# Packing the marked rows of streamed tiles on chip with one-hot matmuls, and one ring for stream and gathers

### What does this kernel compute?

```python
a_hat = adj + eye(8192)                     # adj 8192 x 8192, f32
dinv  = sum(a_hat, axis=1) ** -0.5
out   = layernorm(x + (dinv[:, None] * a_hat * dinv[None, :]) @ (x @ W.T + b))   # x 8192 x 128
```

### What was edited?

A window is now four tiles, and every window is one group. The marked rows of each tile get up to 31 of 32 slots by their rank in the tile; every further marked row of the tile goes to the 32nd slot. With a one-hot matrix of 128 x 32 a tile, matmuls into four column tiles of 32 PSUM partitions each pack the window's marked rows of `own_t` as the tiles lie in SBUF (`ps_pack`). VectorE copies the pack, with the 32nd slots set to zero, to `t_store`, and adds the whole pack to the column sums, so VectorE and TensorE no longer read all streamed tiles for those. The row numbers come from the same one-hot matrices. Rows beyond 31 in a tile are ranked together and listed during the first groups; they make one overflow group, number 9 of 15, the only one whose rows of `own_t` are gathered. More than 128 of them are handled under the condition that was there. Stream and adjacency gathers share one ring of 11 slots, and gathers begin after the twelfth of fourteen windows. `x` lies behind the first quarter of each adjacency row. A slot without a marked row has the number 7,168, out of the gather's bounds.

```diff
 B = 2
 BATCHES = TILES // B
 OWN_BATCHES = OT // B
-CRING = 4
-WT = 8
+WT = 4
+WB = WT // B
 W = TILES // WT
-WB = WT // B
-BOUND = (1, 3, 4, 6, 8, 9)
-GROUPS = 13
-ALL_GROUPS = TILES
-FIRST_GATHER = 4
+SLOTS = P // WT
+KEEP = SLOTS - 1
+OVER_AT = 9
+GROUPS = W + 1
+OVER_GROUPS = -(-(P - KEEP) * TILES // P)
+FIRST_GATHER = 11
 
 OWN_LOAD = (8, 12, 16, 20)
-OWN_ADD = (11, 15, 19, 23)
-DVE_ZEROES = 4
-CENTRE_AT = 10
-DVE_TILES = 6
-VC = DVE_TILES * P
+OWN_ADD = (6, 8, 10, 12)
+CENTRE_AT = 5
+OWN_TURN_AT = (6, 7)
+OWN_SUPPORT_AT = 9
 H = 4
-ROW = N + F
-PART = ROW // H
-
-START = (F,) + (0,) * (H - 1)
-V_COLS = (900,) + (960,) * (H - 1)
-GRING = 3
-TRING = 4
-EXTRA_AT = 6
+PART = N // H
+
+V_COLS = 960
+RING = 11
+SUM_AT = ((31, 47), (3, 51))
+CT = 8
+CHUNKS = TILES // CT
+EXTRA_AT = 10
 EPS = 1e-5
 PAIRS = OT // 2
 BANK = 512
 WARM = 1
+CONSTS = 16
 
 AT_ONCE = GROUPS - 2
...
+
+        def load_no(g, h):
+            return BATCHES + g * H + h
 
         def a_part(g, h):
-            return a_ring[:, a_place(g, h)]
+            return ring[:, load_no(g, h) % RING, 0:PART]
+
+        def a_load(g, h):
+            return ring[:, load_no(g, h) % RING, 0:PART + F * (h == 0)]
+
+        def x_part(g):
+            return ring[:, load_no(g, 0) % RING, PART:]
 
         def a_landed(g, h):
-            return a_in[a_place(g, h)], (g // GRING + 1) * 16
-
-        def t_rows(g):
-            return t_ring[:, g % TRING]
-
-        def t_landed(g):
-            return t_in[g % TRING], (g // TRING + 1) * 16
...
+        def added(w):
+
+            return w + B * sum(at <= w for at in OWN_ADD)
 
         def own_rows(r):
             at = (r // 2) * BANK + (r % 2) * F
             return ps_out[:, at:at + F]
 
...
-                if b >= CRING:
-
-                    sp.wait_ge(found, (b - CRING + 1) * B)
-                    sp.wait_ge(own_added, added(b - CRING))
-                    sp.wait_ge(c_counted, b - CRING + 1)
-                sp.dma_start(c_ring[:, b % CRING],
-                             own_t[b * B * P:(b + 1) * B * P].rearrange("(p k) i -> p k i", k=B))\
-                  .then_inc(c_in[b % CRING], 16)
-                if b == CRING:
+                if b >= RING:
+                    sp.wait_ge(selected, (b - RING) // WB + 1)
+                sp.dma_start(ring[:, b % RING, 0:B * OWN],
+                             own_t[b * B * P:(b + 1) * B * P].rearrange("(p k) i -> p (k i)", k=B))\
+                  .then_inc(c_in[b % RING], 16)
...
+            def own_root_of():
+                pool.wait_ge(own_deg_ready, 1)
+                nc.gpsimd.tensor_tensor(own_dinv[:], own_deg[:], neg_half[:], ALU.pow).then_inc(own_dinv_ready, 1)
+                nc.gpsimd.memset(t_store[:, OVER_AT], 0.0).then_inc(over_zeroed, 1)
+
             def gather(g):
-                pool.wait_ge(at_ready, max(window_of(g), FIRST_GATHER) + 1)
-                if g >= TRING:
-                    pool.wait_ge(multiplied, g - TRING + 1)
-
-                nc.gpsimd.indirect_dma_start(
-                    out=t_rows(g), out_offset=None, in_=own_t,
-                    in_offset=bass.IndirectOffsetOnAxis(ap=row_at[:, g:g + 1], axis=0),
-                    bounds_check=last_t, oob_is_err=False).then_inc(t_in[g % TRING], 16)
+                if g == 0:
+                    pool.wait_ge(selected, FIRST_GATHER + 1)
+                if g == OVER_AT:
+                    pool.wait_ge(over_at_ready, 1)
+                    pool.wait_ge(over_zeroed, 1)
+                    nc.gpsimd.indirect_dma_start(
+                        out=t_store[:, g], out_offset=None, in_=own_t,
+                        in_offset=bass.IndirectOffsetOnAxis(ap=row_at[:, g:g + 1], axis=0),
+                        bounds_check=last_row, oob_is_err=False).then_inc(t_in, 16)
+                else:
+                    pool.wait_ge(at_ready, (g if g < OVER_AT else g - 1) + 1)
                 for h in range(H):
-                    if g >= GRING:
-
-                        pool.wait_ge(v_summed, (g - GRING) * H + h + 1)
-                        pool.wait_ge(a_summed, (g - GRING) * H + h + 1)
-                        if h == 0:
-                            pool.wait_ge(x_turned, g - GRING + 1)
+                    old = load_no(g, h) - RING
+                    if old < BATCHES:
+                        pool.wait_ge(selected, old // WB + 1)
+                    else:
+                        old_g, old_h = divmod(old - BATCHES, H)
+                        if old == BATCHES:
+                            own_root_of()
+                        pool.wait_ge(v_summed, old_g * H + old_h + 1)
+                        pool.wait_ge(a_summed, old_g * H + old_h + 1)
+                        if old_h == 0:
+                            pool.wait_ge(x_turned, old_g + 1)
                     nc.gpsimd.indirect_dma_start(
-                        out=a_part(g, h), out_offset=None, in_=rest[h],
+                        out=a_load(g, h), out_offset=None, in_=rest[h],
                         in_offset=bass.IndirectOffsetOnAxis(ap=row_at[:, g:g + 1], axis=0),
-                        bounds_check=last_row, oob_is_err=False).then_inc(a_in[a_place(g, h)], 16)
+                        bounds_check=last_row, oob_is_err=False).then_inc(a_in[(g * H + h) % RING], 16)
...
-            def number(w):
+            def make_hot(w):
+                tiles = slice(w * WT, (w + 1) * WT)
                 dve.wait_ge(ranked, w + 1)
-                dve.wait_ge(first_ready, w)
...
+                nc.vector.tensor_scalar(rank_cap[:], ps_rank[:, tiles], float(KEEP), None, ALU.min).then_inc(cap_ready, 1)
+                dve.wait_ge(number_ready, w + 1)
+                nc.vector.scalar_tensor_tensor(marked_no[:, tiles], ps_rank[:, tiles], float(KEEP), marked_no[:, tiles],
+                                               ALU.is_lt, ALU.mult).then_inc(main_no_ready, 1)
+                if w >= 2:
+                    dve.wait_ge(selected, w - 1)
+                dve.wait_ge(cap_ready, w + 1)
+                nc.vector.tensor_tensor(hot[:, w % 2], tile_slot[:, w % 2],
+                                        rank_cap[:].unsqueeze(2).to_broadcast([P, WT, SLOTS]), ALU.is_equal)\
                   .then_inc(hot_ready, 1)
-                dve.wait_ge(group_hot_made, w + 1)
-                dve.wait_ge(number_ready, w + 1)
-                nc.vector.tensor_tensor(group_hot[:], group_hot[:],
-                                        marked_no[:, w * WT:(w + 1) * WT].unsqueeze(2).to_broadcast([P, WT, ALL_GROUPS]),
-                                        ALU.mult).then_inc(hot_ready, 1)
-
-            def list_rows(w):
+
+            def keep_rows(w):
                 dve.wait_ge(indexed, w + 1)
-                new = slice(closed(w - 1) if w else 0, closed(w))
-                nc.vector.tensor_tensor(row_sum[:], row_sum[:], ps_idx, ALU.add).then_inc(sum_ready, 1)
-                dve.wait_ge(sum_ready, w + 1)
-                nc.vector.tensor_copy(row_at[:, new], row_sum[:, new]).then_inc(at_ready, 1)
-
-            def add(n, tiles):
+                nc.vector.tensor_scalar(row_at[:, place(w):place(w) + 1], ps_idx[:, w:w + 1], float(REST), None, ALU.add)\
+                  .then_inc(at_ready, 1)
+
+            def keep_pack(w):
+                dve.wait_ge(selected, w + 1)
+                nc.vector.tensor_scalar(t_store[:, place(w)], ps_pack[w % 2], slot_mask[:, w % 2:w % 2 + 1], None, ALU.mult)\
+                  .then_inc(packed, 1)
+                add_own(added(w), ps_pack[w % 2])
+
+            def add_own(n, tile):
 
                 if n >= 1:
                     dve.wait_ge(own_added, n)
-                nc.vector.tensor_tensor(own_sum[:], own_sum[:], tiles[:, :, 0:VC], ALU.add).then_inc(own_added, 1)
+                nc.vector.tensor_tensor(own_sum, own_sum, tile, ALU.add).then_inc(own_added, 1)
...
+            def over_marks():
+
+                nc.vector.scalar_tensor_tensor(over[:], ps_rank, float(KEEP), marks[:], ALU.is_ge, ALU.mult)\
+                  .then_inc(over_ready, 1)
+                dve.wait_ge(over_ready, 1)
+                nc.vector.tensor_tensor(over_value[:, :, 0], row_low[:], over[:], ALU.mult).then_inc(over_value_ready, 1)
+                nc.vector.tensor_tensor(over_value[:, :, 1], row_batch[:], over[:], ALU.mult).then_inc(over_value_ready, 1)
+                nc.vector.tensor_copy(over_value[:, :, 2], over[:]).then_inc(over_value_ready, 1)
...
+            for w in range(W):
+                mark(w)
+                if w >= 1:
+                    keep_rows(w - 1)
+                make_hot(w)
+                if w >= 1:
+                    keep_pack(w - 1)
+                if w == CENTRE_AT:
+                    centre()
+                if w == OWN_SUPPORT_AT:
+                    centre_x()
+                if w == OWN_SUPPORT_AT + 1:
+                    own_supports()
+                if w in OWN_ADD:
+                    n = OWN_ADD.index(w)
```

(176 more changed lines are left out.)

325 lines of the change are left out of this document (175 added, 150 removed).

### Where does the old version spend its time?

The page is one execution under the profiler, slowest core; times in us unless marked ns, Lnnn a source line. Parts: engine busy times, 40 slices in busy tenths (PEclk is TensorE's granted clock), DMA queues, the critical chain, the costliest instruction groups (busy, mean ns, idle before and its releaser), DMA issues.

```text
span 314.2 us, 3228 instructions; the slowest of 8 cores (307.8 to 314.2 us)
## 1 busy us (share of the span) xinstructions
PE 168.0 (53%) x860; PEld 159.1 (51%) x860; DVE 164.4 (52%) x237; ACT 131.0 (42%) x244; POOL 100.2 (32%) x109
## 2 busy tenths in 40 slices
PE   1550676969695998746444270717254341505650
PEld 0550676969695998635444270617254341404540
DVE  6850757987777995596433343333315143334442
ACT  0760555564555850463433343333324143334431
POOL 8930000000000488744461715343342606000012
PEclk9999999999999999969685967766586955576576
DMA  7999999999999999999999999999999999999702
GB/s 211 303 274 304 307 309 352 309 323 327 323 336 313 300 319 313 333 320 335 317 341 338 337 326 330 329 326 354 321 313 324 331 340 333 325 346 320 323 4 67
DMA packets 16919, 96.27 MB, mean 306 GB/s; under 512 B 1776, under 2 KB 4080, under 8 KB 6768
## 3 DMA queue, kind: packets, MB, share of 16 engines
q0 software_dynamic: 9360, 61.27, 58.4%
q1 hardware_dynamic: 7536, 34.74, 34.8%
HBM read 96.40 MB, written 0.52 MB: 308 GB/s over the span
## 4 chain that ended last, share of the span: by engine, by line
DMA 70%; PE 9%; issue 8%; DVE 5%; ACT 3%; POOL 2%; SPq 1%; POOLq 1%; DVEq 0%; ACTq 0%
DMA a_ring<-rest,row_at 45%; DMA c_ring<-own_t 25%; PE ps_idx L690 3%; PE ps_out L742 2%; POOL a_ring L346 2%; DVE a_ring L507 2%; ACT junk L398 2%; ACT a_ring L408 1%; PE ps_out L695 1%; PE ps_turn L726 1%; DVE group_hot L473 1%; PE ps_sup L736 1%; DVE own_sum L488 1%; DVE group_hot L465 0%; POOLq L76 0%
## 5 line engine op out<-in xcount | busy, mean ns | idle before, releaser
L568 DVE TENSOR_REDUCE parts<-a_ring 128x1 f32<-128x960 f32 (+1 forms) x52 | 58.9, 1136 | 95.9 <-DMA a_ring<-rest,row_at 89.2
L408 ACT ACTIVATE a_ring<-a_ring 128x1120 f32<-128x1120 f32 (+1 forms) x52 | 58.3, 1122 | 101.1 <-DMA a_ring<-rest,row_at 101.1
L398 ACT ACTIVATE junk<-c_ring 128x1024 bf16<-128x1024 f32 x56 | 58.7, 1049 | 45.8 <-DMA c_ring<-own_t 45.8
L695 PE MATMUL ps_out<-one,c_ring 128*128 128x1 f32 x224 | 51.3, 351 | 32.3 <-DMA c_ring<-own_t 32.3
L695 PEld LDWEIGHTS ps_out<-one,c_ring 128*128 128x128 f32 x224 | 50.3, 330 | 33.2 <-issue 33.2
L488 DVE TENSOR_TENSOR own_sum<-own_sum,c_ring 128x1536 f32<-128x1536 f32 x28 | 49.1, 1754 | 27.5 <-DMA c_ring<-own_t 26.6
L335 POOL DMA_INDIRECT t_ring<-own_t,row_at x13 | 14.7, 1130 | 151.2 <-DVE row_at L482 87.6
L346 POOL DMA_INDIRECT a_ring<-rest,row_at x52 | 55.7, 1070 | 19.6 <-issue 14.6
L742 PE MATMUL ps_out<-support,t_ring 128*128 128x128 f32 x208 | 44.7, 405 | 3.7 <-DVE support L585 3.7
L742 PEld LDWEIGHTS ps_out<-support,t_ring 128*128 128x128 f32 x208 | 43.7, 319 | 5.2 <-issue 5.2
L756 PE MATMUL ps_sup<-w_t_sb,x_t 128*128 128x128 f32 x26 | 9.2, 455 | 43.5 <-ACT x_t L415 43.5
(11 more groups left out here) (87 smaller groups left out, 131.2 us busy)
## 6 DMA issues: line engine op xcount, KB each, us to landing
c_ring<-own_t SPq DMA_DIRECT2D x28, 1024.0 KB, 12.1
own_block<-own_cols SPq DMA_DIRECT2D x4, 1024.0 KB, 14.6
a_ring<-rest,row_at POOLq DMA_INDIRECT x52, 33.3
base<-x_own SPq DMA_DIRECT2D x1, 512.0 KB, 15.0
out<-base SPq DMA_DIRECT2D x4, 128.0 KB, 1.9
t_ring<-own_t,row_at POOLq DMA_INDIRECT x13, 29.7
w_t_sb<-w_t SPq DMA_DIRECT2D x1, 64.0 KB, 8.7
bias<-b SPq DMA_DIRECT2D x1, 64.0 KB, 9.7
```

The costliest lines, as they stand in the source:

```text
L398: nc.scalar.activation(junk[:, k % 2], c_tile(k), ACT.Abs, accum_out=col_abs[:, k:k + 1])\
L408: nc.scalar.activation(share, share, ACT.Copy, accum_out=parts[:, g, H + h:H + h + 1])\
L568: nc.vector.tensor_reduce(parts[:, g, h:h + 1], a_part(g, h)[:, START[h]:START[h] + V_COLS[h]], AX_X, ALU.add)\
L695: done = nc.tensor.matmul(ps_own_deg[:, r:r + 1], tile[:, r * P:(r + 1) * P], one[:], start=False, stop=last and r == tiles[-1])
```

### What were the times without the change?

| what | value |
|---|---|
| time, median of 3 runs (lowest to highest) | 312.14 us (311.46 to 312.36) |
| the profiled execution, span of its slowest core (the cores: 307.8 to 314.2) | 314.2 us |
| busy: TensorE, VectorE, ScalarE, GpSimd | 168.0, 164.4, 131.0, 100.2 us |
| bytes moved by DMA, mean rate over the span | 96.27 MB, 306 GB/s |
| queue of the stream, the core's own columns and the output | 34.74 MB |
| queue of the gathers | 61.27 MB |
| share of the chain that ended last: DMA | 70% |

### Did it help?

Change in run time: -4.4%.

The changed kernel takes 297.47 us (median of 5 runs, 296.77 to 300.85) against 312.14 us (311.46 to 312.67) for the kernel before: a ratio of 0.9555, 95% interval 0.9504 to 0.9607. That is 14.7 us, two thirds of the 22 us forecast, and inside the range. In the two profiled executions the mean of the cores' spans fell by 19.7 us (311.3 to 291.6 us), the span of the slowest core by 15.2 us (314.2 to 299.0). In 14 other executions of the kernel before, beside the experiments, that mean is 308.3 us. The cores are not more uneven than before: the slowest lies 4.2 us above the mean of the cores in those 14, and 4.3 us in the five executions of the changed kernel.

The account below looks back on a forecast made before the run. The prediction took DMA transfers to bound the kernel, busy 98 to 99% from 20 to 295 us. Removed bytes save 20 us; ring gain (1 to 3 us) and hand-over cost about cancel; it expected 290 us, range 284 to 299 us.

Parts of the forecast that it names:

- the removed gathers: Twelve of the thirteen gathers into t_ring go: 6.55 MB less at about 325 GB/s saves 20 us, all on the path.
- the bytes: All transfers of the core: 96.3 MB were to become about 89.7 MB.
- empty slots: In the gathers: an empty slot seems to move no bytes, so two more groups of gathers add none.
- the marked rows of the core: Rows gathered on this core: about 1,636, from 54.4 MB in rows of 33.3 KB, 29 in each tile of 128.
- The packing of the marked rows: In each window of the stream: costs engine time that should stay hidden; a window of 2 MB takes 6.5 us to stream.
- A window's matmuls: Eight matmuls of 512 columns on TensorE: 9.4 us in sequence, some 2.4 us if the four column tiles overlap.
- The rival, packing in sequence: Column tiles run in sequence, 10.5 us a window; gathers start at 141 us, end near 320 us; chance of slower 0.07.
- the hand-over from stream to gathers: Between stream and gathers: can cost about the ring's 1 to 3 us, since gathers start only after twelve windows.
- the longer ring: In the stream: the ring of 11 slots should take out small stalls, worth 1 to 3 us.

### Why was the prediction right, and where its size was off?

The main cause of the measured gain is the removed bytes. The forecast priced the removed gathers at 20 us, all of it on the path of the DMA engines; putting these gathers back alone, with the rest of the change kept, took the kernel from 0.9555 of the time before to 1.0253, which is 21.8 us more. That step held, and so did those around it: the bytes came to 89 MB, empty slots moved nothing to speak of, and the marked rows of the core that the forecast counted from the queue's bytes are 1,636 in the input too.

The packing of the marked rows by one-hot matmuls stayed hidden behind the stream, as forecast. A window's matmuls were put at 2.4 us if the column tiles overlap and 9.4 us if not; they took 3.3 us, at a granted clock that was mostly at the lower level near the end of the stream (0.50 in the rows from 100 to 115 us). The rival, packing in sequence and near 320 us, did not come.

The step that failed in size is the hand-over from stream to gathers, put at 1 to 3 us and said to cancel the gain of the longer ring. Before the change the DMA engines stand idle there for 1.6 us, after it for 7.0 (means of the cores). From the last landing of the twelfth window to the first gathered packet 12.7 us pass on the slowest core, and the rest of the stream is over by then. The window's own packing, 3.6 us, is a part of this wait. With the first gather after eleven windows in place of twelve, and nothing else changed, the ratio fell to 0.9341, 6.7 us less: 0.9341 x 312.14 is 291.6 us, close to the 290 us forecast, and the idle time there was 1.2 us. The rival to this reading, that starting sooner only moves the hole, came true when the start was moved by three windows: 12.8 us lost and a ratio of 0.9687. With the load of `x_own` in pieces of 4 KB in place of 512 B, and the late start kept, the DMA engines stayed closer together, half of the idle time went and 3.1 us were gained, at the edge of the noise. So the late start and the distance between the engines make this loss together.

A second loss was in no term of the forecast: the uneven end, the time that DMA engines stand idle in the last 20 us of the gathers because others have more left to move. The forecast counted bytes as if they were spread evenly over the 16 engines. Now each core has some 280 to 390 empty slots of 1,920, counted from the input. The uneven end grew from 2.7 to 5.5 us on the mean core and from 3.0 to 8.6 us on core 1, the slowest core of the profiled execution although core 3 moves more bytes (89.1 against 89.8 MB); over all five executions the two are level, at a median of 295.6 us. With all empty slots on the same partitions and the same bytes, the kernel took 4.3 us more by its ratio and the mean core lost 8.9 us at its end: where the empty slots lie counts. The load of `x_own` in larger pieces left the uneven end at 5.5 us, so the small pieces are not its cause. The Trainium skill gives an assignment of partitions to engines ("DMA: Bandwidth & Descriptors", The descriptor swizzle: four neighbouring partitions and the four 32 further on, within one half of 64, to an engine). By an estimate with it, the fullest engine has 2.1 to 5.9 rows more than the mean after the change, the most on core 1, and at most 0.9 before. The traces name no engine, so this agrees in the effect only.

The longer ring was put at 1 to 3 us. In the two traces the same packets moved faster, 399 to 379 ns for 8 KB of the stream and 2% a row for the gathers, together 7 to 8 us of the 28 us by which the transfer time fell on the mean core. But in the trace of the kernel before the mean core takes 311.3 us, while by an estimate from the measured time (312.1 us, less the 1.8 us that the time is longer than the slowest core's span, less the 4.2 us by which that core leads the mean) 306 us is what belongs to it. That leaves about 2 us for faster packets. With the removed gathers put back, an estimate from the mean cores gives some 2 us as well, so it does not hang on the absence of their 4 KB packets. Whether it is the ring, the lighter load of VectorE and TensorE in the stream or, for the gathers, the new pieces of a row was not separated and stays open. So the forecast's 22 us came to 14.7 because 21 us of removed packets and about 2 us of faster ones met two larger losses (5.4 us at the hand-over, 2.8 us at the end).

### What carries over to other kernels?

When transfers bound a kernel, bytes removed come back nearly in full, but only as long as every DMA engine has work: read the DMA share in short windows at each change of phase, and price a start condition by the whole time from landing to the first new packet. Start a new phase so early that what is left of the old one covers that time, and not much earlier: here, where both phases share a ring, one window sooner gained 6.7 us, and three windows sooner lost 4.1 us. Where slots can be empty, spread the filled ones over the DMA engines, and look at how evenly the engines end and not only at the bytes. And before a small gain is read from two traces, compare their spans with the measured times: here the trace of the kernel before was some 5 us longer than they give, more than the gain in question.

### What did the runs show of the hardware?

On the slowest core, from a load of 0.5 MB in pieces of 512 B on, the sixteen completions of a transfer lay 9 to 11 us apart in place of some 2 us, and the distance stayed for the 75 us of stream behind it. With that load in pieces of 4 KB they lay 3 to 6 us apart; two loads of 64 KB, also in pieces of 512 B, were issued beside it in both cases. In the kernel before, with a ring of 4 slots in place of 11, the same load set them 9 us apart and the distance shrank to under 2 us by the end of the stream. That the length of the ring makes this difference was not tried by itself. An out-of-bounds row of an indirect gather is a packet of 4 bytes and 9 ns in the records. And DMA engines move more each near the end of the run, 26 GB/s against 21: those that are left on a core when the others have ended, and also all sixteen of core 3 while core 2 was nearly done (422 GB/s).
